# A graph layer's ring of gathered tiles goes from 16 to 24, and TensorE's conditions at a block's end are put together

### What does this kernel compute?

```python
h = relu(layernorm(x))
xg = h @ W_gcn                                  # 6250 x 128
msg = xg[src] * edge_weight[:, None]            # a gather, 106,250 rows
hid = segment_sum(msg, dst, num_segments=N) + b_gcn
x = x + hid @ W_fc.T + b_fc
h = relu(layernorm(x))
# second layer: Q, K, V = h @ Wq, h @ Wk, h @ Wv; attention over the same edges; batch norm
```

### What does the change do?

`LONG`, the ring's length, goes from 16 to 24, and with it the length of a loop's turn in the first layer (`LP`, 12 pairs instead of 8). The ring of semaphores for the second layer's gathers goes from 8 to 4, which leaves room for the 4 new ones of the first layer. At a block's end TensorE now waits for `h1T` inside the first condition and multiplies by `W_fc` ahead of writing zeros; one condition and one nested condition fall away, since the three counters of evacuated banks start at 1.

```diff
-LONG = 16
+LONG = 24
...
-        kv_gathered = [sem(f"kv_gathered{r}") for r in range(TURN)]
+        kv_gathered = [sem(f"kv_gathered{r}") for r in range(RING)]
...
+            for evacuated in (q_evacuated, k_evacuated, v_evacuated):
+                pe.sem_inc(evacuated, 1)
...
                     with pe.If(blocks > 1):
                         turn_h1(before_last(blocks))
+                        pe.wait_ge(h1T_ready, before_last(blocks))
+                        pe.sem_inc(pe_go, 1)
                     pe.wait_ge(hidden_ready, blocks)
                     pe.sem_inc(pe_go, 1)
+                    nc.tensor.matmul(bank[:, 4, :], hidden, w_fcT, start=True, stop=True).then_inc(fc_done, 1)
                     nc.tensor.matmul(wide[:, bass.ds(sum_bank(blocks), P)], zeros[0:1, :], zeros[0:1, :], start=True,
                                      stop=False)
                     with pe.If(blocks > 1):
-                        pe.wait_ge(h1T_ready, before_last(blocks))
-                        pe.sem_inc(pe_go, 1)
-                    nc.tensor.matmul(bank[:, 4, :], hidden, w_fcT, start=True, stop=True).then_inc(fc_done, 1)
-                    with pe.If(blocks > 1):
-                        with pe.If(blocks > 2):
-                            banks_free(before_last(blocks, 2))
+                        banks_free(before_last(blocks))
                         project(before_last(blocks))
```

More of the change, by code:

```diff
@@ L54, in __init__ @@
         self.fixed = isinstance(self.turn, int)
+        self.ring = ring
         self.n = self.turn * ring + self.r
@@ L65, in wait_gathered @@
         if not self.fixed or 0 <= self.n:
-            engine.wait_ge(sems[self.r], (self.turn + 1) * per)
+            rounds = self.ring // len(sems)
+            engine.wait_ge(sems[self.r % len(sems)], (self.turn * rounds + (self.r // len(sems) + 1)) * per)
     def wait_ring(self, engine, sems, per, back=0):
@@ L588, in step1 @@
                 if it.exists:
-                    it.wait(sp, v_evacuated)
+                    it.wait(sp, v_evacuated, back=-1)
                     sp.sem_inc(sp_go, 1)
-                    it.wait(sp, k_evacuated)
+                    it.wait(sp, k_evacuated, back=-1)
                     sp.sem_inc(sp_go, 1)
                     sp.dma_start(node_rows(kv_dram, it.n), kv_out).then_inc(kv_stored, 16)
-                    it.wait(sp, q_evacuated)
+                    it.wait(sp, q_evacuated, back=-1)
                     sp.sem_inc(sp_go, 1)
@@ L603, in _ @@
             sp.wait_ge(rows_stored, 64 * NB)
-            sp.wait_ge(q_evacuated, NB)
+            sp.wait_ge(q_evacuated, NB + 1)
             sp.wait_ge(h1T_ready, NB)
@@ L744, in gather_kv @@
                     in_offset=bass.IndirectOffsetOnAxis(ap=gather_rows[:, 2 * it.r + t:2 * it.r + t + 1], axis=0),
-                ).then_inc(kv_gathered[it.r], 16)
+                ).then_inc(kv_gathered[it.r % RING], 16)
             def step2(turn, place):
@@ L883, in step2 @@
                     count = min(RING, PAIRS - it.n) if it.fixed else RING
-                    for i in range(-TURN, -RING):
-                        Item(turn, place, RING + i, PAIRS, TURN).wait_gathered(act, kv_gathered)
+                    for back in range(1, RING + 1):
+                        Item(turn, place, -back, PAIRS, TURN).wait_gathered(act, kv_gathered)
                     act.sem_inc(act_go, 1)
@@ L1200, in step2 @@
                     it.wait(dve, score_ready, back=2)
-                    it.wait_ring(dve, kv_gathered, 32)
+                    it.wait_gathered(dve, kv_gathered)
                     it.wait(dve, queries_ready)
@@ L1411, in _ @@
             turn_h1(NB)
-            banks_free(NB - 1)
+            banks_free(NB)
             project(NB)
-            pe.wait_ge(q_evacuated, NB)
-            pe.wait_ge(k_evacuated, NB)
-            pe.wait_ge(v_evacuated, NB)
+            banks_free(NB + 1)
             pe.wait_ge(rows_cleared, 1)
```

### Where does the old version spend its time?

The page is one execution under the profiler, slowest core; times in us unless marked ns, Lnnn a source line. Parts: engine busy times, 40 slices in busy tenths (PEclk is TensorE's granted clock), DMA queues, the critical chain, the costliest instruction groups (busy, mean ns, idle before and its releaser), DMA issues. The chain is left out here.

```text
span 3942.7 us, 76317 instructions
## 1 busy us (share of the span) xinstructions
PE 3046.3 (77%) x10864; PEld 1482.3 (38%) x10865; DVE 2424.8 (61%) x4216; ACT 1846.3 (47%) x7083; POOL 2310.9 (59%) x2824
## 2 busy tenths in 40 slices
PE   6848888878878888887888888888888888888660
PEld 4524444444444444443333333333333333333220
DVE  5532222222222222223898988898889888999889
ACT  2401111111111111112888888888888888888430
POOL 0134555555555555552777777777777777777525
PEclk9957777777777777777999999999999999999995
DMA  4413333333333333334888888888888888888628
GB/s 122 112 43 86 88 86 87 87 87 87 87 87 87 88 88 87 87 87 139 266 271 273 269 268 273 264 273 270 273 268 273 268 273 270 274 271 273 205 83 215
DMA packets 268500, 699.61 MB, mean 177 GB/s; under 512 B 41072, under 2 KB 89532, under 8 KB 267920
## 3 DMA queue, kind: packets, MB, share of 16 engines
q0 software_dynamic: 161792, 544.33, 43.7%
q1 hardware_dynamic: 106128, 150.31, 12.8%
HBM read 614.24 MB, written 80.24 MB: 176 GB/s over the span
## 5 line engine op out<-in xcount | busy, mean ns | idle before, releaser
L730 POOL DMA_INDIRECT arena<-xg_rows,gather_rows x880 | 840.0, 955 | 934.4 <-PE bank L1381 538.7
L898 ACT ACTIVATE arena<-arena 128x64 f32<-128x64 f32 x5104 | 1269.0, 334 | 15.1
L742 POOL DMA_INDIRECT arena<-kv_rows,gather_rows x928 | 903.0, 973 | 526.6 <-issue 455.9
L1429 PE MATMUL bank<-arena 128*128 x1856 | 928.4, 623 | 329.3 <-DVE arena L1203 228.4
L1381 PE MATMUL bank<-arena 128*128 128x128 f32 x1760 | 493.2, 398 | 300.5 <-issue 196.8
L1203 DVE TENSOR_TENSOR arena<-arena,bank 128x1024 f32<-128x1024 f32 x464 | 565.3, 1218 | 200.8 <-DMA arena<-kv_rows,gather_rows 125.2
L1429 PEld LDWEIGHTS bank<-arena 128*128 128x128 f32 x1856 | 316.6, 190 | 763.2 <-issue 763.2
L1369 PE MATMUL bank<-arena 128*128 128x512 f32 x1176 | 588.7, 663 | 0.7 <-ACT arena L836 0.7
L1209 DVE TENSOR_REDUCE arena<-arena 128x16 f32<-128x1024 f32 x464 | 561.8, 1211 | 0.1
L1163 DVE TENSOR_SCALAR arena<-column,att 128x128 f32<-128x128 f32 x880 | 254.0, 351 | 487.1 <-issue 304.4
L1448 PE MATMUL bank<-arena 128*64 128x260 f32 x3712 | 519.5, 398 | 8.7 <-DVE att L1194 7.1
(11 more groups left out here) (154 smaller groups left out, 2068.2 us busy)
## 6 DMA issues: line engine op xcount, KB each, us to landing
kv_rows<-arena SPq DMA_DIRECT2D x49, 512.0 KB, 2.8
arena<-in_x_dram SPq DMA_DIRECT2D x96, 256.0 KB, 2.8
arena<-kv_rows,gather_rows POOLq DMA_INDIRECT x928
arena<-xg_rows,gather_rows POOLq DMA_INDIRECT x880, 2.6
x_rows<-arena SPq DMA_DIRECT2D x98, 128.0 KB, 2.8
h_rows<-arena SPq DMA_DIRECT2D x98, 128.0 KB, 2.9
q_rows<-arena SPq DMA_DIRECT2D x49, 256.0 KB, 3.3
arena<-q_rows SPq DMA_DIRECT2D x98, 128.0 KB, 4.8
```

What stands on the lines that cost most here:

```text
L730: pool.indirect_dma_start(out=xg_in[:, 2 * it.r + t, :], out_offset=None, in_=xg_dram, in_offset=bass.IndirectOffsetOnAxis(ap=gather_rows[ ...
L742: pool.indirect_dma_start(out=kv_in[:, it.r % RING, t, :], out_offset=None, in_=kv_dram, in_offset=bass.IndirectOffsetOnAxis(ap=gather_row ...
L898: last = nc.scalar.activation(message[:, it.r % RING, t, h, 0:DH], kv_in[:, it.r % RING, t, D + h * DH:D + (h + 1) * DH], ACT.Copy, scale= ...
L1429: last = nc.tensor.matmul(bank[:, 2 * (it.r % 2) + t, :], onehotT[:, it.r % 2, t, :], q_ring[:, bass.ds(windows[t] % QR * D, D)], start=Tr ...
```

### What were the times without the change?

| | us |
|---|---|
| time, median of 3 runs | 3939.41 |
| the profiled execution's own time | 3944.47 |
| its span | 3942.7 |
| TensorE busy (matmul) | 3046.3 |
| VectorE busy | 2424.8 |
| GpSimd busy | 2310.9 |
| ScalarE busy | 1846.3 |
| from 400 to 1000 us: TensorE, VectorE, GpSimd, ScalarE | 484.26, 156.27, 322.62, 85.79 |
| granted clock of TensorE from 400 to 1000, from 1900 to 3700 | 0.71, 0.99 of full speed |

### Faster or slower?

Change in run time: +13.7%.

| | before | after |
|---|---|---|
| time, median of 3 runs, us | 3939.41 | 4477.37 (4472.6 to 4479.76) |
| ratio | | 1.1369, 95% interval 1.1353 to 1.1385 |
| profiled execution: own time, span, us | 3944.47, 3942.7 | 4472.6, 4470.9 |
| 400 to 1000 us: TensorE, GpSimd busy, us | 484.26, 322.62 | 387.85, 230.65 |
| granted clock of TensorE, 400 to 1000 us | 0.71 | 0.65 |

The account below looks back on a forecast made before the run. The prediction took TensorE's own instruction stream to set the first layer's pace. From 3939 us it took 9 for fewer turns and 10 for merged conditions, giving 3920; it forecast 3921 us, between 3897 and 3943.

Parts of the forecast that it names:

- The loop body holds 24 tiles instead of 16, so 18 turns fall away: 9 us less.: First-layer loop: of some 55 turns 18 fall away, each saving a jump back taken as 0.5 us, 9 us in all.
- A longer ring lets GpSimd and VectorE run ahead of an engine that doesn't wait for them, worth nothing by itself.: First layer: gathers are already ahead of TensorE, so a ring of 24 by itself gains nothing.
- Merged conditions at a block's end, by estimate 0.2 us for a condition, over 48 blocks: 10 us.: TensorE's block end, first layer: a condition with its register work takes 0.2 us, so 48 blocks give some 10 us.
- If the array sets the pace, the zeroing matmul behind the FC matmul costs 48 x 0.8 = 38 us; held off, since the tiles queue up behind the projection.: Rival at first-layer block ends: zeroing delays the projection, costing 38 us, less 9 for turns: 3968 us; slower given 0.14.

### Why was the prediction wrong?

The forecast was 3921 us, a little faster; measured were 4477 us.

**The main cause.** The change makes the turn of TensorE's first-layer loop too long for what the engine keeps of its instructions. TensorE's code for a block's end stands in the loop four times for each group of four tiles, of which only the first copy is ever run. So with 24 tiles in a turn instead of 16 the turn has 1,029 instructions in the built kernel instead of 759, and from then on every turn fetches again: 405 packets of 16.4 KB on the instruction queue q8 against 26. The branches that jump over a block's end, or back to the turn's start, wait for the fetch: 115 of them took over 1 us, 467.6 us in all, where before 3 took 10.8 us. Two runs show that it is the length of the code and neither the ring nor the order: with two copies of the block's end in each place instead of four, ring and order as changed, the kernel took 3991.86 us; and the kernel before, with two copies added that are never run, took 4921.66 us.

The lost time is seen at the array. From the first matmul of the projection (to K, V and Q) to its last it runs the same 3,346 matmuls in 2079.9 us instead of 1547.4. It stands still for 722.7 us of them instead of 293.8, and it is busy for 1357.2 us instead of 1253.6, at a granted clock of 0.66 instead of 0.72. So 104 of the 532.5 us are the same matmuls at a lower clock. With the two copies it stood still for 335.5 us and the clock was 0.70: the lower clock came and went with the standing still, but no run changes one without the other.

The Trainium skill, "Runtime: NRT & Kernel Launch", section "Instruction fetch mechanics", says that TensorE holds 128 KiB of instructions, 2,048 of them, refilled in blocks of 16 KiB over the sequencer's own DMA queue, and that a taken branch to a target outside the current two blocks forces a fetch. The trace agrees on the packets and on a branch that waits, but not on two blocks: a turn before is 1,527 instructions in the compiled program, six blocks by an estimate from the Trainium skill's figures, and between 450 and 1690 us nothing was fetched on q8. The compiled program has more instructions than the built kernel, as most matmuls here are two matmuls and two weight loads (880 tiles leave 1,760 matmul records) and a transpose is one of each. Counted in it, without labels, a turn is 1,527 before, 1,487 with the merged end alone and 1,263 with two copies, below the Trainium skill's 2,048, and 2,229 after, 2,283 with the ring alone and 2,167 with six copies, above it. The runs split at the same place; they don't tell the limit itself.

**"The loop body holds 24 tiles instead of 16, so 18 turns fall away: 9 us less."** This is the step that failed. It counted the turns and never asked how long one is: what a longer turn costs was put at nothing, without a reason. The same fact, six groups of tiles in a turn instead of four, had a second effect that was not among the rivals at all, the fetches of every turn, and it was some fifty times as large (450 us, the 532.5 of the stretch above less the 82.3 by which the merged block end alone lengthens it). The gain itself was also too large: a jump back takes 0.208 us and not 0.5, so 18 of them are 3.7 us. With two copies of the block's end and its old order, so that nothing is fetched in the loop, the ring of 24 took 3916.52 us and the ring of 16 took 3920.75 us, no more apart than that.

**"A longer ring lets GpSimd and VectorE run ahead of an engine that doesn't wait for them, worth nothing by itself."** Right, by the same two runs, 3916.52 and 3920.75 us. GpSimd's 388.8 us of standing still in the profile before was an engine that is ahead, and a longer ring gained nothing from it.

**"Merged conditions at a block's end, by estimate 0.2 us for a condition, over 48 blocks: 10 us."** The sum prices one condition, though two fall away (19 us). The size was about right, its worth was not. With the merged end alone TensorE's stream reached the projection 3.97 us after the closing matmul, against 4.20 before (medians), and 48 x 0.23 = 11 us. But there it then stood 1.49 us until the array began the projection, where before it had stood 0.25 us. What the stream gained it waited away.

**"If the array sets the pace, the zeroing matmul behind the FC matmul costs 48 x 0.8 = 38 us; held off, since the tiles queue up behind the projection."** (The FC matmul is the one by `W_fc`.) Here the wrong side was taken, and the price was half of the true one. With the merged block end alone the kernel took 4029.41 us, 88 more than before. TensorE's stream does run ahead, but not without end: at each block it stands at the projection until the seventh of its 24 matmuls begins. That moment came 1.01 us later by the later start of the projection (5.46 us after the matmul that closes the bank, against 4.45) and 0.88 us later because the first seven matmuls took longer (5.06 us against 4.18). 48 x 1.89 = 91 us against 88 measured.

Taken together, in the stretch from the first projection matmul to the last: with the merged block end alone, ring and turn as before, it is 82.3 us longer than before (the array stands still 49.6 us more and is busy 32.7 us more), so the fetches are left with some 450 of the 532.5 us. That the long branches' 457 us and the 88 us add up to 545, near the 538 measured, is partly luck: the branches' time isn't lost one for one. With six copies the long branches took 1,030 us more than before, while the kernel lost 980 us and the array stood still 842 us longer. With the ring alone 490 us were lost: the array stood still 420 us more, as long as the long branches' time grew, and was busy 64 us more at a clock of 0.66. What stays open: the merged end cost 88 us with the ring of 16 and 70 to 75 with the ring of 24, and of the 38 us between the runs with a merged end (4029.41 and 3991.86 us) some 16 go to the shorter code and 4, within the noise, to the ring; the rest wasn't placed.

### What carries over to other kernels?

A longer ring, when the loop's turn is the ring, lengthens the turn's code on every engine, with all the code in it that is only jumped over; before unrolling further, count a turn's instructions and look at the instruction queues' packets in the profile, as a rise in them was the first sign. Here that was TensorE's queue q8; the other instruction queue, q14, went from 554 packets to 415 while the kernel got slower. Waits put down to "issue" can be looked up in the records of the engine's own stream: here every branch of over 1 us waited for a fetch. And TensorE's stream ran ahead of its array only by so much, so moving a small matmul of 0.79 us out of a wait and in front of a long run of them cost its full time and more, 1.89 us a block.

### What did the runs show of the hardware that was not expected?

- A taken branch of TensorE took 0.21 us where nothing was fetched, and mostly 3.4 to 5.1 us, at most 5.6, where it waited for a fetch in the kernel after. In the kernel with six copies the median branch over a block's end took 3.48 us, and a fetch on q8 began 1.03 us after the branch. The fetch of 16.4 KB itself took 1.26 us on average, and the stream went on 1.4 us (median) after it had ended.
- No run lies between the two regimes. With 759 instructions in a turn the first layer's loop fetched nothing on q8 between 450 and 1690 us; with 1,029 it fetches some 11 packets a turn (379 more packets over 35 turns).
- TensorE's stream stopped at the projection until its seventh matmul began, at 48 of 49 blocks of all eight kernels, with ring 16 or 24 and with either order: 17 of 24 matmuls, with their weight loads, were still waiting then. The Trainium skill, "Advanced Engine Details and Errata", section "Engine Queue Depths", gives 64 for TensorE; what was seen waiting here is nearer to 34 (17 matmuls and 17 weight loads).
- The projection's first matmuls follow each other at 0.86 us and the later ones at 0.43 us, at the two levels of the granted clock, 1.2 and 2.4 GHz (0.50 of full speed from 1060 to 1064 us of the kernel before, 1.00 from 1068.4 to 1074). With the merged order the lower level lasted longer into the projection, and the 0.88 us that its first seven matmuls took longer were nearly half of the 1.89 us that it cost a block.
